# Router products with the weights held in TensorE, GpSimd's scatters reordered, bias rows moved

**Trace summary.** The page is one execution under the profiler, slowest core; times in us unless marked ns, Lnnn a source line. Parts: engine busy times, 40 slices in busy tenths (PEclk is TensorE's granted clock), DMA queues, the critical chain, the costliest instruction groups (busy, mean ns, idle before and its releaser), DMA issues. The chain is left out here.

```text
span 1756.9 us, 27876 instructions
## 1 busy us (share of the span) xinstructions
PE 1505.8 (86%) x10048; PEld 1083.1 (62%) x10048; DVE 1101.2 (63%) x2542; ACT 770.8 (44%) x1681; POOL 717.6 (41%) x629
## 2 busy tenths in 40 slices
PE   3528999999974799999989998999963999999996
PEld 2427999999963235435534554444432899999995
DVE  6653455555535878878978799778634654455552
ACT  1122434344422165665656656666642344434341
POOL 2673555555535303500440336030143455555562
PEclk7559999999986699999989999999985999999998
DMA  9337333444224311221121312231112444333441
GB/s 346 118 104 226 94 92 93 97 97 97 25 25 146 118 36 30 84 74 38 40 72 56 117 31 71 75 111 49 33 48 96 121 97 97 94 92 93 97 97 64
DMA packets 129735, 157.79 MB, mean 90 GB/s; under 512 B 15419, under 2 KB 118405, under 8 KB 129488
## 3 DMA queue, kind: packets, MB, share of 16 engines
q1 hardware_dynamic: 104016, 121.70, 21.9%
q0 software_dynamic: 24192, 33.69, 10.0%
q10 hardware_dynamic: 1392, 0.63, 0.1%
HBM read 92.45 MB, written 68.85 MB: 92 GB/s over the span
## 5 line engine op out<-in xcount | busy, mean ns | idle before, releaser
L1011 ACT ACTIVATE PR<-bank 128x512 f32<-128x512 f32 (+3 forms) x768 | 349.9, 491 | 213.5 <-PE bank L1001 155.5
L951 DVE TENSOR_REDUCE MX<-bank 128x1 f32<-128x512 f32 (+3 forms) x608 | 366.0, 656 | 78.3 <-PE bank L940 46.7
L582 DVE CAST HH<-GE 128x512 fp32r<-128x512 f32 x256 | 116.2, 454 | 329.1 <-ACT GE L539 326.6
L668 POOL DMA_INDIRECT token_sum<-YS,GOAL x120 | 198.2, 1652 | 301.2 <-ACT YS L557 251.4
L539 ACT ACTIVATE GE<-bank 128x512 f32<-128x512 f32 x256 | 153.7, 601 | 341.8 <-PE bank L486 329.3
L499 PE MATMUL bank<-W2H,HH 128*128 128x256 f32 x1024 | 291.1, 284 | 8.8 <-DVE HL L584 8.8
L499 PE MATMUL bank<-W2L,HH 128*128 128x256 f32 x1024 | 291.0, 284 | 0.0
L499 PE MATMUL bank<-W2H,HL 128*128 128x256 f32 x1024 | 290.1, 283 | 0.0
L998 PE MATMUL bank<-STQ,STK 99*128 99x512 bf16 (+3 forms) x768 | 248.6, 335 | 17.6 <-ACT PR L1011 13.5
L936 PE MATMUL bank<-STK,STQ 96*128 96x512 bf16 (+3 forms) x768 | 236.8, 345 | 19.9 <-DVE MX L951 15.1
L499 PEld LDWEIGHTS bank<-W2H,HH 128*128 128x128 f32 x1024 | 194.4, 190 | 19.0 <-DVE HL L584 10.7
(11 more groups left out here) (144 smaller groups left out, 2288.7 us busy)
## 6 DMA issues: line engine op xcount, KB each, us to landing
WRAW<-in_L_ffn_w_dram SPq DMA_DIRECT2D x32, 1024.0 KB, 9.0
XR<-expert_rows SPq DMA_DIRECT2D x32, 518.0 KB, 5.1
qk_parts<-PT SPq DMA_DIRECT2D x32, 384.0 KB, 2.6
STQ<-qk_parts SPq DMA_DIRECT2D x192, 64.0 KB, 2.3
STK<-qk_parts SPq DMA_DIRECT2D x192, 64.0 KB, 2.3
expert_rows<-ZERO SPq DMA_DIRECT2D x16, 518.0 KB, 11.3
token_sum<-X SPq DMA_DIRECT2D x8, 1024.0 KB, 6.4
X<-in_L_attn_x_dram SPq DMA_DIRECT2D x4, 1024.0 KB, 15.7
```

The source lines that it names most:

```text
L582: nc.vector.tensor_copy(HH[:, f % 4, :], GE[:, f % 2, :]).then_inc(s["h_hi"], 1)
L668: nc.gpsimd.indirect_dma_start(out=acc[ph][:, :], out_offset=bass.IndirectOffsetOnAxis(ap=GOAL[:, k, t:t + 1], axis=0), in_=YS[k][:, t, :] ...
L951: nc.vector.tensor_reduce(rows, o, AX.X, ALU.max).then_inc(at["mx_red"], 1)
L1011: nc.scalar.activation(PR[:, n % (2 * GH), 0:cols], STB[n % 2][:, 0:cols], ACT.Exp, scale=SCORE_SCALE).then_inc(at["exp"], 1)
```

**Old kernel.**

| what | value |
|---|---|
| time, median of 3 runs | 1765.4 us (1762.85 to 1766.34) |
| profiled execution: time, its span | 1758.81 us, 1756.9 us |
| TensorE busy | 1505.8 us (86% of the span) |
| VectorE, ScalarE, GpSimd busy | 1101.2, 770.8, 717.6 us |
| TensorE busy in 100 to 120, 120 to 140, 140 to 160, 160 to 180, 180 to 200 us | 0.00, 13.46, 18.83, 17.23, 20.00 us |
| granted TensorE clock in 20 to 100 us | 0.50 to 0.59 of full speed |

**Task.**

```python
def ffn(x, router_w, w1, w2, bias):          # 4096 tokens of 256
    scores = softmax(xf @ router_w)           # 8 experts
    expert_weights, top_experts = top_k(scores, 2)
    for k in range(2):                        # each choice: 512 rows per expert, the rest dropped
        y = dispatch_compute(xf, top_experts[:, k], w1, w2, 512)   # gelu(xe @ w1) @ w2
        out = out + y * expert_weights[:, k][:, None]
    return out + bias
x = x + 0.5 * ffn(layernorm(x), router_w, w1, w2, bias)
x = x + attention(layernorm(x))               # 16 heads of 16, causal
x = x + 0.5 * ffn(layernorm(x), router_w, w1, w2, bias)
```

**Change tried.** Router products: the 8 router columns become the stationary operand and 512 tokens the moving one, six matmuls per half batch; ScalarE copies the 8 x 512 logits to SBUF, and TensorE turns them back by eight small transposes. The sum of high and low parts is now made in PSUM, so VectorE's copy `LA` is gone. In the interleaved routing the logits take jobs 37, 38 and 39 instead of 37. GpSimd's norm of batch 3 moves from behind (batch 0, choice 1) to behind (batch 1, choice 0). The load of batch 1's X moves ahead of the first fills, that of batch 2 ahead of the second. The bias rows of the first mixture layer are added in eight pieces beside the first block of the first expert instead of ahead of it, and X is stored after the weights of expert 1 are asked for. `XN2` shares its place with `WH` and `WL`; `outs` counts the additional semaphore steps.

```diff
+        def half_pe(pe, l, b, half, bk):
+            pe.wait_ge(l["lo"], 2 + 4 * b + 2 * half + 2)
+            cols = slice(half * C, half * C + C)
+            ops = [(w, x, d) for w, x in ((0, XTH), (NE, XTH), (0, XTL)) for d in range(DH)]
+            for i, (w, x, d) in enumerate(ops):
+                ins = nc.tensor.matmul(bk[0:NE, :], RW[:, d, w:w + NE], x[:, d, cols], start=(i == 0), stop=(i == len(ops) - 1))
+            ins.then_inc(l["tp"], 1)
+
+        def half_act(act, l, b, half, bk):
+            act.wait_ge(l["tp"], 4 + half + 1 + outs(l) * b)
+            nc.scalar.activation(LGT[:, half * C:half * C + C], bk[0:NE, :], ACT.Copy).then_inc(l["hi"], 1)
 
-        def logit_pe(s, bk):
+        def logit_pe(pe, s, l, b, bk):
             for t in range(TPB):
-                tok = slice(t * P, t * P + P)
-                o = bk[:, t * 2 * NE:(t + 1) * 2 * NE]
-                for d in range(DH):
-                    nc.tensor.matmul(o, XTH[:, d, tok], RW[:, d, :], start=(d == 0), stop=False, skip_group_check=True)
-                for d in range(DH):
-                    ins = nc.tensor.matmul(o[:, 0:NE], XTL[:, d, tok], RW[:, d, 0:NE], start=False, stop=(d == 1),
-                                           skip_group_check=True)
+                if t % 4 == 0:
+                    pe.wait_ge(l["hi"], 4 + t // 4 + 1 + outs(l) * b)
+                ins = nc.tensor.transpose(bk[:, t * NE:t * NE + NE], LGT[:, t * P:t * P + P], ident[0:NE, 0:NE])
             ins.then_inc(s["logits"], 1)
...
-            logit = bk[:, 0:TPB * 2 * NE].rearrange("p (t e) -> p t e", t=TPB)
-            k.add(nc.vector.tensor_copy(LA[:, :, :], logit[:, :, NE:]))
-            k.sync()
-            nc.vector.tensor_tensor(LG[:, :, :], logit[:, :, 0:NE], LA[:, :, :], ALU.add).then_inc(s["lg"], 1)
+            nc.vector.tensor_copy(LG[:, :, :], bk[:, 0:TPB * NE].rearrange("p (t e) -> p t e", t=TPB)).then_inc(s["lg"], 1)
...
-            for b in range(NB) if ph == 0 else (NB - 1,):
-                start_sync(sp, ph, b)
             for e in range(NE - 1):
                 for part in ("w1_hi", "w2_hi", "w1_lo", "w2_lo"):
                     sp.wait_ge(s[part], NF * e + NF)
                 weights_sync(sp, s, e + 1)
+                if e == 0:
+                    for b in range(NB) if ph == 0 else (NB - 1,):
+                        start_sync(sp, ph, b)
...
-            if ph == 0:
-                start_dve(dve)
             xe_dve(dve, s, 0, 0)
             numbers_dve(dve, s, 0, 0)
             for e in range(NE - 1):
                 for k in range(TOPK):
-                    block_dve(dve, s, e, k, False)
+                    block_dve(dve, s, e, k, False,
+                              beside=(lambda f: start_dve(dve, f)) if ph == 0 and e == 0 and k == 0 else None)
...
-        def start_dve(dve):
-
-            for b in range(NB):
-                nc.vector.tensor_tensor(xb(b), xb(b), FB[:, :].unsqueeze(1).to_broadcast([P, TPB, D]),
-                                        ALU.add).then_inc(ff[0]["biased"], 1)
+        def start_dve(dve, f):
+
+            rows = X[:, f * NS:f * NS + NS, :]
+            nc.vector.tensor_tensor(rows, rows, FB[:, :].unsqueeze(1).to_broadcast([P, NS, D]), ALU.add).then_inc(ff[0]["biased"], 1)
...
-            | {33 + i: ("turn_route", i) for i in range(4)} | {37: ("logit", 0), 44: ("rank", 0)}
+            | {33 + i: ("turn_route", i) for i in range(4)} | {37: ("half", 0), 38: ("half", 1), 39: ("logit", 0), 44: ("rank", 0)}
...
-                if prev and step == 39:
+                if prev and step == 41:
                     route_act(act, rt[1], b - 1)
...
             x_sync(0)
+            x_sync(1)
             sp.wait_ge(su["zeros"], 1)
             fill_sync(0)
-            x_sync(1)
+            x_sync(2)
             fill_sync(1)
-            x_sync(2)
             x_sync(3)
...
             for n, (b, c) in enumerate(((0, 0), (0, 1), (1, 0), (1, 1), (2, 0), (3, 0), (2, 1), (3, 1))):
                 pool.wait_ge(su[f"filled{c}"], FILLED)
                 route_pool(pool, rt[0], b, XNS[b], SLTS[b], (c,))
-                if n in (0, 1):
-                    route_norm(2 + n)
+                if n in (0, 2):
+                    route_norm(2 + n // 2)
```

More of the change, by code:

```diff
@@ L142, in build @@
         hctx = ExitStack()
+        XN2 = sb("XN2", [P, TPB, DR], F32, hctx)
         XN3 = sb("XN3", [P, TPB, DR], F32, hctx)
@@ L147, in build @@
         WL = sb("WL", [P, 4, DH, D], F32R)
+        sb("PAD", [P, 2 * TPB * DR - 8 * DH * D], F32)
         RW = sb("RW", [P, DH, 2 * NE], F32R)
@@ L163, in build @@
         RSTD = sb("RSTD", [P, NB * TPB], F32)
-        LA = sb("LA", [P, TPB, NE], F32)
+        LGT = sb("LGT", [NE, SEQ], F32)
         LG = sb("LG", [P, TPB, NE], F32)
@@ L227, in build @@
         A = sb("A", [P, TPB, DR], F32)
-        XNS = [XN, A, sb("XN2", [P, TPB, DR], F32), XN3]
+        XNS = [XN, A, XN2, XN3]
         ident = KC[:, K_ID:K_ID + P]
@@ L299, in turn_pe, with outs @@
             ins.then_inc(s["tp"], 1)
+        def outs(s):
+            return 4 if s is ln["att"] or s is pj else 6
         def turn_act(act, s, b, i, bk):
-            act.wait_ge(s["tp"], 1 + i + 4 * b)
+            act.wait_ge(s["tp"], 1 + i + outs(s) * b)
             nc.scalar.activation(XTH[:, :, i * 2 * P:(i + 1) * 2 * P],
@@ L306, in turn_dve @@
         def turn_dve(dve, s, b, i, bk):
-            dve.wait_ge(s["hi"], 1 + i + 4 * b)
+            dve.wait_ge(s["hi"], 1 + i + outs(s) * b)
             cols = slice(i * 2 * P, (i + 1) * 2 * P)
@@ L334, in route_act @@
             nc.scalar.activation(EW[:, :, :], DW[:, :, :], ACT.Exp).then_inc(s["exps"], 1)
-        CHOICE_LINKS, SLOT_LINKS = 4, 18
+        CHOICE_LINKS, SLOT_LINKS = 3, 18
         def choice_dve(dve, s, b, bk):
@@ L710, in start_sync @@
         def start_sync(sp, ph, b):
-            sp.wait_ge(ff[ph]["biased"], b + 1)
+            sp.wait_ge(ff[ph]["biased"], 2 * (b + 1) if ph == 0 else b + 1)
             rows = acc[ph][bass.ds(b * SEQ, SEQ), :].rearrange("(t p) d -> p t d", p=P)
@@ L1102, in released @@
             return {"proj": (pj["added"], 4 * b + i + 1), "qk": (at["qb"], 8 * b + i + 1), "v": (at["vn"], 4 * b + i + 1),
-                    "logit": (rt[1]["lg"], 1 + b), "rank": (rt[1]["rank"], 1 + b)}[what]
+                    "half": (ln["r1"]["hi"], 4 + i + 1 + outs(ln["r1"]) * b), "logit": (rt[1]["lg"], 1 + b), "rank": (rt[1]["rank"], 1 + b)}[what]
         def job_pe(pe, b, what, i, before, bk=AUX):
@@ L1125, in job_pe @@
                 v_pe(b, i, bk)
+            elif what == "half":
+                half_pe(pe, ln["r1"], b, i, bk)
             elif what == "logit":
-                pe.wait_ge(ln["r1"]["lo"], 6 + 4 * b)
-                logit_pe(rt[1], bk)
+                logit_pe(pe, rt[1], ln["r1"], b, bk)
             else:
@@ L1136, in job_act @@
                 qk_act(act, b, i, bk)
+            elif what == "half":
+                half_act(act, ln["r1"], b, i, bk)
         def job_dve(dve, b, what, i, bk=AUX):
@@ L1148, in job_dve @@
                 choice_dve(dve, rt[1], b, bk)
-            else:
+            elif what == "rank":
                 slot_dve(dve, rt[1], b, bk)
@@ L1261, in build @@
         BEGIN_ONLY = "turn_qkv", "qk", "v"
-        END = alone("turn_out", 4), alone("proj", 4), alone("turn_route", 4), alone("logit", 1), alone("rank", 1)
+        END = alone("turn_out", 4), alone("proj", 4), alone("turn_route", 4), alone("half", 2), alone("logit", 1), alone("rank", 1)
         def begin(n):
@@ L1348, in _ @@
                     turn_pe(l, XNS[b], i, bank[i % 2])
-                pe.wait_ge(l["lo"], 6 + 4 * b)
-                logit_pe(rt[0], bank[6])
+                for half in range(2):
+                    half_pe(pe, l, b, half, bank[2 + half])
+                logit_pe(pe, rt[0], l, b, bank[6])
                 rank_pe(pe, rt[0], b, bank[7])
@@ L1394, in _ @@
                     turn_act(act, ln["r0"], b, i, bank[i % 2])
+                for half in range(2):
+                    half_act(act, ln["r0"], b, half, bank[2 + half])
                 route_act(act, rt[0], b)
@@ L1470, in _ @@
             out_dve(dve, NB - 1, NG - 1, 1)
-            turns, projs, turns2, logit, rank = END
+            turns, projs, turns2, halves, logit, rank = END
             for what, i in turns + projs:
```

**Estimate beforehand.** GpSimd's scatters bound the kernel until the first expert's matmuls, then TensorE. 16 us less about 2 and 2.5 leaves 11.5; plus 1.5 and 1, minus about 1: 13 us less, 1752.5 us, between 1746.5 and 1760.

**Outcome.** Faster: a run takes 0.99% less time than it did.

| | before | after |
|---|---|---|
| time, median of 9 runs each | 1763.08 us (1757.58 to 1766.88) | 1747.4 us (1740.37 to 1753.3) |
| ratio to before, with its 95% interval | | 0.9901 [0.9886, 0.9917] |
| profiled execution: time, span | 1758.81, 1756.9 us | 1742.36, 1740.3 us |
| TensorE, VectorE, ScalarE, GpSimd busy | 1505.8, 1101.2, 770.8, 717.6 us | 1493.6, 1104.7, 779.1, 714.6 us |

The kernel is 1.0% faster: 17.5 us by the ratio (1763.08 x 0.0099; the interval runs from 14.6 to 20.1 us), 16.6 us between the two profiled spans.

A forecast was written before the change was run, and what follows sets the result against it.

The forecast's parts named there:

- the wait for the second choice: First expert: TensorE already waits 5.1 us for the second choice's rows, bias adds fall beside those scatters; 2.5 us given back.
- about 2 come back: First mixture layer's routing: of 16 us gained, about 2 are lost because GpSimd then waits for the last batch's routing.
- only 1 to 1.5 us per batch: Router products before the first expert: twelve 512-column products at half clock save 1 to 1.5 us per batch.
- The norm order: GpSimd before the last batch's norm: the new order takes away 8.47 us of idle time.
- The early load: Start of the routing: input loaded ahead of the fills, with the logits, starts the first scatters about 4 us earlier.
- The bias rows: First expert: adds no longer hold first choice's scatters, 3.7 us gained; 8.9 us of adds beside second choice's, 2.5 given back.
- The weights of expert 1: First mixture layer: loading them before the stores of X may return 1.5 us.
- The route behind attention: Last batch's router after attention: may return another 1 us.
- the two ScalarE copies per batch within attention: Within attention: the added copies cost about 1 us in all.
- The forecast of a slower end: Bias adds starve TensorE and slow GpSimd by 8.9 us, attention's copies and waits cost more: about 1770 us; slower, chance 0.03.
- up to the first expert's second block (11.5 forecast): First expert starts some 14 us earlier; after 2.5 us given back at the second choice's rows, 11.5 us remain.

**Why the prediction was right in direction and wrong in size.**

1752.5 us had been forecast, 13 us less than before; 1747.4 us was measured. The change took away 17.5 us by the ratio, and the two profiled spans differ by 16.6.

**The main cause.** The time fell because GpSimd's last scatter of the second choice ends 15.1 us earlier, at 120.8 instead of 135.9 us: the chain of scatters starts 4.95 us sooner and is 10.2 us shorter, 8.47 of them the idle time before the last batch's norm, the rest less time beside the bias adds (2.4 us of stretch instead of 4.0, which the prediction had added up to 3.7). In the eight kernels that were profiled the first layer was done 383.7 to 385.8 us after TensorE began on the second choice's rows, whatever had moved those. With the bias rows put back ahead of the first expert, its first product came 4.4 us later, but the second choice's rows only 1.8 and the end of the layer 1.7 us. That the wait for the second choice takes part of the gain, as the prediction said, was right.

**The step that failed** was "about 2 come back, because the last batch's routing is then what GpSimd waits for", with router products at the half clock that save "only 1 to 1.5 us per batch". Nothing came back: the last batch is routed at 85.0 us and GpSimd reaches it at 87.5. A batch takes 2.3 to 4.2 us less (17.7 to 18.2 instead of 20.3 to 21.9). The prediction had the saving too small in two ways. It left out that the first six of a batch's twelve products run beside the last splits (in batch 2 until 0.9 us after them), so that only the second six and the small transposes, 2.6 to 2.7 us, come behind them. And the products did not stay at the half clock: the second six took 0.23 us each in all four batches, the first six 0.23 to 0.46. No run separates the two; by these rows the second six at the half pace of 0.42 us would take 1.1 us longer, an estimate. With everything but the new products the last scatter ended at 128.6 us and the gain was about 8.5 us, so taking the products out of the whole costs 7.8 of the 15.1 us; alone they brought 2.7.

**Nor do the parts add up one by one.** The norm order alone brought nothing that the times show (ratio 0.9991 [0.9971, 1.0011]): the 8.47 us of idle became 10.86 us ahead of the last batch's scatters, as that batch was not routed sooner, and in that execution even 4 us later. With short products the same order is worth 4.4 us at the last scatter. The early load likewise: the first scatter starts at 36.91 us in the kernel before, with the early load and the old products at 35.63, and with the new ones at 31.96. The prediction looked at the right next producer, the last batch's routing, and took it to be 2 us slower than it was.

**The bias rows** the prediction had right: 2.5 us were given back for them beside the second choice's scatters, and 2.4 us of stretch were measured there; the lead of 17.5 us at the first expert's first product shrank to 15.2 at its second choice.

**The weights of expert 1**, asked for ahead of the stores of X, were to return 1.5 us. They returned more and it was lost again. ScalarE's wait of 3.4 us for them vanished, and expert 1's rows were ready on ScalarE 18.9 us earlier (152.53 instead of 171.40), up from 15.2. Then GpSimd made seven splits of expert 1's weights back to back, and a cast of VectorE that began 0.02 us after the first of them took 5.69 us instead of 0.43, and ended 0.29 us after the last. ScalarE and TensorE waited for it, and from there on the gain is 15.1 us. The rows of GpSimd, VectorE and ScalarE:

```profile
155.46 1.29 POOL L615 TENSOR_TENSOR W1L<-WRAW,W1H 128x256 fp32r<-128x256 f32 x1
...
159.65 1.23 POOL L615 TENSOR_TENSOR W1L<-WRAW,W1H 128x256 fp32r<-128x256 f32 x1
```

```profile
155.48 5.69 DVE L594 CAST HH<-GE 128x512 fp32r<-128x512 f32 x1
```

```profile
161.99 0.60 ACT L551 ACTIVATE GE<-bank 128x512 f32<-128x512 f32 x1 [3.59 <-DVE HL L596]
```

All four kernels that ask for the weights first have such an operation of 5.5 to 5.7 us on VectorE beside the seven splits; the other four have none above 2.9 us. So the sum is zero where 1.5 us had been forecast. That the splits hold the cast is read from the times; no run moved them.

**The route behind attention** was to give 1 us. From attention's last output to the last scatter it took 63.4 to 65.1 us in the three kernels with the old products and 60.3 to 61.3 us in the five with the new ones: some 3 us. There the first six products did run at the half clock, 0.42 us each, and still VectorE's wait for the logits fell from 7.15 to 4.62 us:

```profile
1309.30 1.87 PE L324 MATMUL bank<-XTH,RW 128*8 128x512 f32 x4 [0.56 <-DVE XTL L315]
1310.97 1.05 PE L324 MATMUL bank<-XTL,RW 128*8 128x512 f32 x2
```

**Left open:** the two ScalarE copies per batch within attention, for which 1 us was allowed. From attention's first exponential to its last output it took 679.2, 685.7 and 686.7 us with the old products and 680.6 to 685.7 us with the new ones. Executions differ by more than any such cost. In the two profiles of before and after it is 679.2 and 681.2 us, 2 us lost, and nothing shows whether the copies have a part in them.

The forecast of a slower end, bias adds that starve TensorE, did not happen. By terms, between the two profiles: 15.2 us up to the first expert's second block (11.5 forecast), none in the end from the weights (1.5), 2 lost within attention (1), some 3 gained behind it (1). That is 16.2 of the 16.6 us by which the spans differ.

**What to carry to other kernels.**

Follow the gain to the transfer that the busiest engine waits for later on: here an expert that starts 17.5 us earlier is worth 15.2, because its second input did not come earlier by more. Where one engine's queue in program order is the bottleneck, reordering it may only move the gap unless the work that it waits for also gets shorter; look up which producer comes next in line before counting an idle time as won. And where a few columns meet many rows, holding the few columns in TensorE and streaming the rows is worth a look: 12 matmuls in place of 32, beside two small copies and eight transposes, cut the wait for logits from 11.6 to 3.2 us over four batches. Long VectorE operations with two inputs in SBUF are better kept away from GpSimd's scatters, and GpSimd's splits from VectorE's casts: here the first cost 2.4 us and the second, by its times, 3.7.

**What the runs showed of the hardware that had not been expected.**

**The new products ended at the full pace, the old ones at the half pace.** In the kernel before, the small router matmuls of batches 0, 2 and 3 began at 0.11 us each and fell to 0.215 while they followed one another without a gap (in batch 0 from 21.5 us); in batch 1 all took 0.215. With 512 columns the first four of batch 0, from 17.76 us, took 0.35 us each and the four from 19.64 took 0.23. The granted clock in 20 to 40, 40 to 60 and 60 to 80 us was 0.54, 0.50 and 0.59 before and 0.74, 0.66 and 0.74 after. One record does not fit: the profile with the norm order alone lists a granted clock of 1.00 up to 140 us, while its router products took 0.36 us in the mean, longer than in the kernel before (0.32).

**A scatter that begins beside a VectorE operation with two inputs in SBUF ends 0.85 us after that operation.** The scatters at 112.29, 114.15 and 116.35 us end 0.84 to 0.85 us after the bias add beside each. A subtraction does the same: the scatter at 86.29 us begins 0.10 us after one, takes 1.16 instead of 0.97 us, and ends 0.84 us after it. These are rows of the whole change:

```profile
86.19 0.42 DVE L618 TENSOR_TENSOR W2L<-WRAW,W2H 128x256 fp32r<-128x256 f32 x1
...
111.17 0.69 DVE L596 TENSOR_TENSOR HL<-GE,HH 128x512 fp32r<-128x512 f32 x1
111.78 1.22 DVE L710 TENSOR_TENSOR X<-X,FB 128x1024 f32<-128x1024 f32 x1
...
113.98 1.22 DVE L710 TENSOR_TENSOR X<-X,FB 128x1024 f32<-128x1024 f32 x1
...
116.18 1.22 DVE L710 TENSOR_TENSOR X<-X,FB 128x1024 f32<-128x1024 f32 x1
```

```profile
86.29 1.16 POOL L428 DMA_INDIRECT expert_rows<-XN,SLT  x1 [0.30 <-issue]
```

In the eight profiles 82 scatters begin at least 0.03 us after such an operation and over 0.14 us ahead of its end, 15 of them beside a bias add and 65 beside a subtraction, and all 82 end 0.83 to 0.86 us after it. The order of the two decides: the scatter at 110.98 us began 0.19 us ahead of the subtraction at 111.17 and took 1.00 us. Where a subtraction was only 0.02 us ahead, in three cases, it was the subtraction that gave way (0.74 us instead of 0.69), and the scatter took 0.97. So a bias add costs more because it is longer: beside a subtraction of 0.42 us the scatters took 0.99 to 1.24 us. The Trainium skill's page "SBUF — State Buffer", section "Who interferes with whom", says that VectorE and GpSimd share a pair of ports as an exclusive lock, and that a VectorE instruction with two inputs in SBUF contends with a GpSimd instruction that reads SBUF; the trace agrees by the numbers above. The same section reports a probe in which such an operation did not stall transfers; here adds and subtractions held the scatters back, so the measurement decides.
